# Moving one weight half from VectorE to GpSimd, and six idle matmuls ahead of a turn

### What does this kernel compute?

```python
def _L0_xattn_ref(q, k, v, ...):          # q = layernorm(x), k = v = ctx
    log_f = jax.nn.log_sigmoid(fg)         # fg, ig: gates from [q, k, v]
    cs = jnp.cumsum(log_f, axis=-1)
    log_D = where(mask, cs[..., :, None] - cs[..., None, :], -inf) + ig[..., None, :]
    max_log_D = jnp.max(log_D, axis=-1, keepdims=True)
    D = jnp.exp(log_D - max_log_D)
    C = (qh @ kh.T / sqrt(dh)) * D
    normalizer = jnp.maximum(jnp.abs(C.sum(-1)), jnp.exp(-max_log_D))
    h = (C / (normalizer + EPS)) @ vh
    return layernorm_of_heads(h) * out_w
def _L0_ffn_ref(x, gate_w, w1, b1, w2, b2):
    topk_scores, topk_idx = jax.lax.top_k(softmax(xf @ gate_w), 2)
    h = gelu(einsum('td,edf->etf', xf, w1) + b1)   # 8 experts, 256 -> 1024 -> 256
    y = einsum('etf,efd->etd', h, w2) + b2
    ...
x = x + _L0_xattn_ref(_layernorm(x), ctx, ctx, ...)
x = x + _L0_ffn_ref(_layernorm(x), ...)
```

### What was edited?

The low half of the fourth piece of each step (the second half of w2) is made by GpSimd instead of VectorE: one operation scales the stage in place, the next subtracts the high half. It counts in a semaphore of its own, and the sync queue and TensorE wait on that one where the piece matters. In each steady body with an `after`, TensorE runs six matmuls of 512 columns whose result nobody reads, after `decay` of `step` has freed their bank and before the first turn of the next x.

```diff
--- before.py
+++ after.py
@@ -268,6 +268,8 @@
         s_w = [sem(f"weights_in{p}") for p in range(2)]
         s_hi = sem("weights_high")
         s_lo = sem("weights_low")
+        s_lp = sem("weights_low_by_pool")
+        s_ls64 = sem("weights_scaled_by_pool")
         c_dn = Chain(sem("dve_next"), DVE_NEXT)
         c_dh = Chain(sem("dve_here"), DVE_HERE)
         c_an = Chain(sem("act_next"), ACT_NEXT)
@@ -440,8 +442,11 @@
                 def weights(step, n):
 
                     g, half, q = number(step), n % 2, n // 2
-                    if n >= 2 or some(step, 1):
-                        sp.wait_ge(s_lo, g * 4 + (n - 1))
+                    if n != 1 and (n or some(step, 1)):
+                        sp.wait_ge(s_lo, g * 3 + max(n - 1, 0))
+                        sp.sem_inc(s_held, 1)
+                    elif n == 1 and some(step, 1):
+                        sp.wait_ge(s_lp, g)
                         sp.sem_inc(s_held, 1)
                     dst = stage[:, half, :]
                     if half:
@@ -556,7 +561,8 @@
                 for p in range(2):
                     for done in s_sc[p]:
                         sp.wait_ge(done, SLOTS_FULL[p] * SCATTERED)
-                sp.wait_ge(s_lo, 4 * NSTEP)
+                sp.wait_ge(s_lo, 3 * NSTEP)
+                sp.wait_ge(s_lp, NSTEP)
                 for k in range(3):
                     load(Turn(0, 0), k)
                 sp.wait_ge(s_pv, (NSTEP - 1) * SB)
@@ -659,11 +665,27 @@
                                 xfn[:, step[1], j, :], None, bounds_check=TABLE - 1,
                                 oob_is_err=False).then_inc(s_sc[step[1]][k], 16)
 
+                def weights_low(step):
+
+                    g = number(step)
+                    pool.wait_ge(s_hi, g * 4 + 4)
+                    pool.sem_inc(s_held, 1)
+                    hi, lo = (w2s[:, bass.ds(g, 1), a, FC // 2:FC, :].rearrange("p a c d -> p (a c d)")
+                              for a in range(2))
+                    pool.tensor_scalar(stage[:, 1, :], stage[:, 1, :], W_SCALE, None, ALU.mult).then_inc(s_ls64, 1)
+                    pool.wait_ge(s_ls64, g + 1)
+                    pool.tensor_tensor(lo, stage[:, 1, :], hi, ALU.subtract).then_inc(s_lp, 1)
+
                 def body(last, step, nxt, after):
+                    if nxt is not None:
+                        weights_low(nxt)
                     if last is not None:
                         scatter(last)
 
                 def first_steps():
+                    weights_low(S0)
+                    weights_low(S1)
+                    weights_low(S2)
                     scatter(S0)
 
                 first_steps()
@@ -1222,6 +1244,13 @@
                         pe.matmul(ps_h[:, :], ident_h[:, :], never[:, :].unsqueeze(1).broadcast_to([P, SB, P]),
                                   start=True, stop=True)
 
+                def stream_turned(step, n):
+
+                    pe.wait_ge(s_ee, number(step) * (2 * SB) + 2 * SB)
+                    for _ in range(n):
+                        pe.matmul(ps_t[:, :], ident_h[:, :], never[:, :].unsqueeze(1).broadcast_to([P, SB, P]),
+                                  start=True, stop=True)
+
                 def stream_between(step, n):
                     g = number(step)
                     if some(step, 1):
@@ -1337,6 +1366,7 @@
                     if last is not None:
                         xf_left(last, 0)
                     if after is not None:
+                        stream_turned(step, 6)
                         turn(after, 0)
                     if nxt is not None:
                         turn_a(nxt)
@@ -1618,6 +1648,7 @@
                     return expert
 
                 pe.sem_inc(s_l2, L20)
+                pe.wait_ge(s_lp, NSTEP)
                 sixth, last = NEXT_LAST, LAST
                 scores(last, 3)
                 stream_before(last, 2, 3)
@@ -1975,7 +2006,6 @@
                         x1_of(step)
                     if nxt is not None:
                         c_of(nxt, 1)
-                        weights_low(nxt, 3)
                     if nxt is not None and after is None:
                         early_counts()
                         early_list()
@@ -2002,7 +2032,6 @@
                     max_log_decay(S0)
                     c_of(S0, 0)
                     next_stats(S2)
-                    weights_low(S0, 3)
                     c_of(S0, 1)
                     gate_bias(S1)
                     weights_low(S1, 0)
@@ -2022,7 +2051,6 @@
                     c_of(S1, 0)
                     x1_of(S0)
                     gate_bias(S2)
-                    weights_low(S1, 3)
                     x1_stats(S0)
                     c_of(S1, 1)
                     x1_norm(S0)
@@ -2047,7 +2075,6 @@
                     gate_bias(S3)
                     x1_stats(S1)
                     c_of(S2, 1)
-                    weights_low(S2, 3)
                     log_f(S3)
                     records(S0)
```

### What does the profiler show before the change?

The page is one execution under the profiler, slowest core; times in us unless marked ns, Lnnn a source line. Parts: engine busy times, 40 slices in busy tenths (PEclk is TensorE's granted clock), DMA queues, the critical chain, the costliest instruction groups (busy, mean ns, idle before and its releaser), DMA issues.

```text
span 651.0 us, 20048 instructions
## 1 busy us (share of the span) xinstructions
PE 613.8 (94%) x6736; PEld 528.8 (81%) x6737; DVE 486.9 (75%) x1330; ACT 324.1 (50%) x767; POOL 191.7 (29%) x185
## 2 busy tenths in 40 slices
PE   1799998999999899999999999999999999999995
PEld 1567777777777768998898989888989899999994
DVE  3456988799999898995788876757575756777773
ACT  3677887787979746634433232323232323333331
POOL 3000002232424233136435432322232323222223
PEclk9898998899999999999999999999999999999999
DMA  4433525465755517232464432324132323323111
GB/s 146 150 114 123 197 99 198 133 198 170 240 174 175 198 69 244 78 68 89 68 172 119 86 68 36 60 42 66 33 63 34 67 36 68 55 49 60 18 19 18
DMA packets 55049, 66.71 MB, mean 102 GB/s; under 512 B 5473, under 2 KB 50721, under 8 KB 54833
## 3 DMA queue, kind: packets, MB, share of 16 engines
q1 hardware_dynamic: 41552, 48.13, 23.9%
q0 software_dynamic: 13296, 17.32, 14.6%
q10 hardware_dynamic: 112, 0.08, 0.0%
HBM read 41.50 MB, written 24.92 MB: 102 GB/s over the span
## 4 chain that ended last, share of the span: by engine, by line
PE 69%; DVE 18%; ACT 5%; DMA 3%; issue 2%; SPq 1%; POOL 0%; ACTq 0%; DVEq 0%; POOLq 0%
PE scores L1528 28%; PE gate_bank L1539 15%; PE pv L1539 13%; PE pv L1272 3%; DVE decay_slots L1773 3%; DVE w_halves L1764 2%; PE turn_bank L1519 2%; DMA weight_stage<-in_L_ffn_w 1%; DVE work L1804 1%; DVE bn_parts_x L1661 1%; DMA ctx_slots<-in_ctx 1%; PE pv L1270 1%; DVE work L1809 1%; DVE bn_parts L1661 1%; ACT x_slots L726 1%
## 5 line engine op out<-in xcount | busy, mean ns | idle before, releaser
L1053 ACT ACTIVATE decay_slots<-scores,b_turned 128x256 f32<-128x256 f32 (+1 forms) x312 | 124.7, 452 | 241.9 <-PE scores L1528 223.8
L1528 PE MATMUL scores<-x_slots,w_halves 128*128 128x256 f16 (+1 forms) x1872 | 209.2, 263 | 0.0
L1528 PEld LDWEIGHTS scores<-x_slots,w_halves 128*128 x1872 | 176.9, 98 | 19.5
L657 POOL DMA_INDIRECT expert_rows<-xf_rows,slot_i x64 | 70.3, 1098 | 216.9 <-issue 106.2
L1539 PE MATMUL gate_bank<-w_halves,q_and_k_halves 128*128 x912 | 115.4, 273 | 0.0
L679 POOL DMA_INDIRECT out_rows<-v_centred_and_one,row_ids x37 | 59.7, 1612 | 132.3 <-DVE v_centred_and_one L2170 101.4
L1539 PEld LDWEIGHTS gate_bank<-w_halves,q_and_k_halves 128*128 128x128 f16 x912 | 85.4, 98 | 8.3
L1539 PE MATMUL pv<-w_halves,decay_slots 128*128 x792 | 89.9, 273 | 0.0
L1539 PEld LDWEIGHTS pv<-w_halves,decay_slots 128*128 128x128 f16 x792 | 77.3, 98 | 9.3 <-issue 0.2
L679 POOL DMA_INDIRECT out_rows<-work,row_ids x34 | 54.5, 1602 | 100.0 <-DVE work L2170 75.1
L1272 PEld LDWEIGHTS pv<-v_centred_and_one,decay_slots 128*128 128x128 f32 x512 | 64.9, 198 | 1.6
(11 more groups left out here) (257 smaller groups left out, 843.5 us busy)
## 6 DMA issues: line engine op xcount, KB each, us to landing
weight_stage<-in_L_ffn_w SPq DMA_DIRECT2D x32, 512.0 KB, 4.3
x_slots<-in_x SPq DMA_DIRECT2D x16, 512.0 KB, 4.6
weight_stage<-expert_rows SPq DMA_DIRECT2D x30, 272.0 KB, 3.2
ctx_slots<-in_ctx SPq DMA_DIRECT2D x8, 512.0 KB, 6.5
out_rows<-x_slots SPq DMA_DIRECT2D x8, 512.0 KB
v_centred_and_one<-expert_rows SPq DMA_DIRECT2D x9, 272.0 KB, 3.1
expert_rows<-v_centred_and_one SPq DMA_DIRECT2D x9, 272.0 KB
expert_rows<-xf_rows,slot_i POOLq DMA_INDIRECT x64, 3.5
```

What stands on the lines that cost most here:

```text
L657: pool.indirect_dma_start(table, bass.IndirectOffsetOnAxis(ap=sloti[:, step[1], j, k:k + 1], axis=0), xfn[:, step[1], j, :], None, bounds_ ...
L1053: ins = act.activation(hf[:, f * R:f * R + tr.rows(0)], ps_s[:, q, n * R:n * R + tr.rows(0)], ACT.Gelu, bias=b1T[:, bass.ds(expert, 1), f] ...
L1528: ins = pe.matmul(o, w, xh[:, tr.slot(0) % 2, b, k, 0:tr.rows(0)], start=(a == 0 and k == 0 and b == 0), stop=(a == 1 and k == KC - 1))
```

### What were the times without the change?

| | |
|---|---|
| time, median of 3 | 648.78 us (646.12 to 652.04) |
| profiled execution | 652.88 us, span 651.0 us |
| TensorE (PE) busy | 613.8 us, 94% |
| VectorE (DVE) busy | 486.9 us, 75% |
| ScalarE (ACT) busy | 324.1 us, 50% |
| GpSimd (POOL) busy | 191.7 us, 29% |
| line 1764, low halves on VectorE | 32 operations, 38.9 us busy, 1219 ns each |
| mean granted clock of TensorE | 0.982 |

### What was predicted before the run?

VectorE (25.73 us busy) and TensorE (25.87) were taken to bind attention's 27.39 us steps together. Gains of 5.2 us and 1 us summed to 6.2, 5.5 after some hindrance: 643.3 us, range 640 to 649.

### Did it help?

New time over old: 1.0195, so slower.

The change made the kernel slower. It took 662.28 us (median of 10 runs, 657.66 to 678.30) and the kernel before, run beside it, 649.75 us (646.08 to 653.34); the ratio is 1.0195, 95% interval 1.0153 to 1.0236. The run of 678.30 us ran at a mean granted clock of 0.961 where the others had 0.975 to 0.985, and the ratio leaves it out. The profiled execution took 661.65 us with a span of 659.6 us.

The account below looks back on a forecast made before the run.

Parts of the forecast that it names:

- Ready in time: Steady steps: GpSimd is free from 181.8, its scatter out, and ready before the sync queue needs it at 186.
- Some hindrance: Between GpSimd and VectorE: an allowance that lowered the summed gain from 6.2 to 5.5 us.
- The size of the pair: GpSimd's two passes, each up to twice VectorE's 1.14 us: 2.3 to 4.6 us.
- a gain of 0.9 us and not 1.5 to 3.5: First steady step: piece ready at 97 to 99 instead of 100.55, so ctx lands 1.5 to 3.5 us earlier.
- The prediction's own way to no gain: GpSimd's passes over 6 us or holding VectorE up, ctx late, clock falling, matmuls delaying the turn: 650 us.
- The term of 5.2 us: First steady step: turn starting 1.4 us earlier plus 3.8 us lost to the low clock, together 5.2 us.
- only 0.3 us: Each steady step: VectorE loses 1.14 us of work, but TensorE sets 0.3 us of gain, 1 us in all.
- some 0.5 us before the last scores: TensorE's idle time there in each steady step, beside 1.04 us before the turn, which the idle matmuls eat.

### Why was the prediction wrong?

The prediction was 643.3 us, 640 to 649; the change took 662.28 us, where the kernel before took 649.75, and the sign was wrong. In what follows the turn of x is the group of TensorE's transposes of the next x and ctx, of which there is one in each of the loop's four bodies before the last, and "the four bodies" is the time from the turn of the fourth x to that of the eighth. The piece is the low half that the change moved, and the scatter GpSimd's indirect DMAs, which stand ahead of the piece in its order.

**The main cause.** The length of GpSimd's two operations on 1024 columns, 5.0 us a piece: they give the piece late to a queue with the ctx load behind it, and they hold up VectorE. With the same order, waits and idle matmuls, but a pair on 64 columns (960 columns left out), the kernel took 646.42 us: 16 us less than the change and no more than the kernel before. The pair alone, without the idle matmuls, took 660.78 us against 651.33 for the kernel before beside it.

**Ready in time: wrong, and most of what the loop lost.** The prediction held that GpSimd is free of its scatter when it is needed, at 181.8, and ready before the sync queue needs the piece at 186. That was read from one late body. In the second body of the loop ScalarE's high half was done at 123.96, the scatter held GpSimd until 128.15, and the piece was ready at 133.2; the kernel before had it from VectorE at 131.1 although it ran behind a low clock. With the idle matmuls alone VectorE gave it 17.6 us after the turn of x, in the change GpSimd gave it 21.5 us after. Behind the piece the queue held the ctx load, which landed at 142. With the ctx load issued ahead of that wait the change took 655.92 us, 6.4 less, and the four bodies of the loop 109.5 us instead of 119.1, near the 108.2 with 64 columns. With the piece made in four chunks, which takes longer but hardly holds VectorE up (2.9 us in all instead of 15.2), the kernel took 671.46 us.

**"Some hindrance" of 0.7 us: undersized, some eightfold at the least.** A full pair that nobody waits for, beside short ones, cost the kernel 6.0 us over the short ones alone (652.43 and 646.42 us). In the change VectorE's operations took 15.2 us more than their shortest, in 15 places, none of which the kernel before has (1.2 us of it in two operations that only stood behind a held one). An operation of 4 elements took 2.10 us instead of 0.16, until GpSimd's subtraction had ended. The 15.2 us are more than the 9.7 that VectorE was relieved of. The blow to TensorE is what counts: its scores waited 1.67 us for VectorE, the granted clock fell to 0.50 for about 10 us, and that body took 33.25 us instead of 27.4.

**The two causes feed each other, and I can't split the 16 us cleanly.** In the change the second scatter took 23.2 us, where the kernel before had 19.0; the next pair started later and fell beside the short routing operations. With ctx first the second and third scatters took 16.9 and 17.0 us, and each of the four pairs between 128 and 215 us held VectorE up by only 0.4 to 0.7 us. That the late loads lengthen the scatter is not shown: with the idle matmuls alone, and no piece on GpSimd, the first two took 22.2 and 21.8 us. Of the 16 us, a full pair that nobody waits for accounts for 6.0; the other 10 are left for the waiting and what follows from it. But that pair also stood earlier in the third body (13.4 us after the turn of x, not 16.2), so neither figure is the price of one cause alone.

**The size of the pair: mis-sized.** The estimate of 2.3 to 4.6 us came from doubling a VectorE pass of 1.14 us. It measured 5.0 us; the scaling alone took 2.8 us, 2.3 times VectorE's whole pass (1219 ns in the page). Ahead of the loop's first body the piece was ready 5.2 us after the high half (102.24 after 97.06), and on VectorE it had been 6.1 us (100.55 after 94.43): a gain of 0.9 us and not 1.5 to 3.5.

**The part before the loop: left out.** Three pairs run there as well. Beside the first two of them single small operations of VectorE took 2.12 and 2.04 us in the change; after the second TensorE stood idle for 1.74 us, and its clock fell to 0.61 on the mean from 72 to 76 us. Such pieces were never in the sum. This is also most of what stayed when the ctx load was put first in the loop: the four bodies were then as fast as with the idle matmuls alone (109.5 and 110.2 us), but the turn of the fourth x came at 86.9 us instead of 79.0, after the same idle time of 1.74 us and 10 us at the lower clock. How much of it is the hold-up and how much the later piece was not parted there.

**The prediction's own way to no gain: seen, but priced at no loss.** It named GpSimd holding VectorE up by as much as it relieves it, ctx as late as before and a clock that falls all the same, and put that at 650 us. The hold-up and the late ctx both came, and the clock fell in another body, at the wait before the scores; what one late piece does to the bodies behind it was not in the price.

**Right in kind, and hidden.** The idle matmuls keep the clock through the wait for ctx: alone they gave a ratio of 0.9951, and the clock was 1.00 where it had been 0.50. The term of 5.2 us, for them and the earlier ctx together, was read from one execution of 652.88 us and taken off a median of 648.78. The kernel before doesn't lose that much in every run (646.05 to 654.79 us, with granted clocks from 0.992 down to 0.980), and by the ratio the matmuls alone gave some 3 us. The 1.14 us taken from VectorE in each body was forecast to give only 0.3 us, TensorE setting the rest: with 64 columns the four bodies took 108.2 us, with the matmuls alone 110.2, 0.5 us a body. The 0.3 rested on an idle time of some 0.5 us before the last scores, which the trace has as 0.40.

### What carries over to other kernels?

Before work moves to an idle engine, follow that engine's own order in every body, not in one: here an in-order scatter of 20 us stood ahead of the new work, and a queue behind it held a load that had nothing to do with it. Ask which loads stand behind a wait in the same queue, and put the urgent one first. Idle matmuls in a gap that was there anyway cost nothing here and kept the clock; where a wait comes out elsewhere, in this case before the scores, they didn't help.

### What did the runs show of the hardware?

- Some VectorE operations that met GpSimd's subtraction waited until it had ended, others not at all. Operations with two inputs in SBUF, and a scaling of 4 elements, waited up to 2.0 us beside it, while the c product, which reads PSUM, and the batch statistics ran at their usual 1.22 and 1.39 us. The Trainium skill, "SBUF — State Buffer", section "SBUF: two separate sides", calls the shared port pair an exclusive lock which whoever starts first keeps for the whole instruction; for the subtraction the traces agree. GpSimd waits in its turn: started beside VectorE's x1 addition at 190.07, its subtraction took 2.59 us instead of 2.13.
- GpSimd's scaling, whose row lasts 2.8 us, held different operations for different lengths. An operation with two inputs in SBUF beside the scaling that began at 187.82 was done at 188.92, after the scaling's first 1.1 us, and the x1 addition, with two inputs in SBUF, ran in its usual 1.22 us from 190.07, before the scaling's row ended at 190.61. By that page's whole-instruction rule it should have waited; here the measurement decides, or the row is longer than the hold, since spans on GpSimd are rough. But a scaling of 4 elements on VectorE, with one input, that began at 130.05, 1.9 us into the row of GpSimd's scaling (128.17 to 130.98), took 0.97 us instead of 0.17 and ended only with that row; for it the trace agrees with the rule.

```profile
130.05 0.97 DVE L1698 TENSOR_SCALAR var_eps_x<-mean_var_x 128x4 f32<-128x4 f32 x1
...
188.14 0.78 DVE L1725 SCALAR_TENSOR_TENSOR minus_abs_f<-gates 128x32 f32<-128x32 f32 x1
...
190.07 1.22 DVE L1847 TENSOR_TENSOR x_slots<-x_slots,work 128x1024 f32<-128x1024 f32 x1
```

- GpSimd's time grows by 2.5 ns a column for the scaling (0.37 us at 64, 2.77 at 1024) and 1.9 ns for the subtraction (0.30 and 2.13), so each operation has some 0.2 us that don't depend on its columns: four chunks took 6.4 us for the piece.
- The length of one idle time doesn't tell whether the clock falls. It fell to 0.50 within one of 2.37 us in the kernel before and one of 1.67 us in the change, and 1.7 us after one of 1.14 us (until 130.75) with GpSimd's half alone; it stayed at 1.00 after 1.04 us in the kernel before and after 1.94 us (until 135.50) in the change.
